# A convolution and attention layer on eight cores: banks, loads and sums of the convolution's head rearranged

**Trace summary.** How to read it: one execution, slowest core, us unless ns; L and a number is a source line. 1 busy time by engine, 2 the same in 40 slices (tenths; PEclk the granted TensorE clock), 3 DMA queues, 4 the chain that set the end, 5 groups by cost and what they waited for, 6 DMA issues and landing times. The chain is left out here.

```text
span 393.4 us, 6399 instructions; the slowest of 8 cores (389.4 to 393.4 us)
## 1 busy us (share of the span) xinstructions
PE 338.5 (86%) x2364; PEld 248.4 (63%) x2364; DVE 262.7 (67%) x638; ACT 167.6 (43%) x284; POOL 111.0 (28%) x134
## 2 busy tenths in 40 slices
PE   3587768988899999997998998999988887798995
PEld 1476668887898887784876664564633586376322
DVE  4799935696857957757877968989930248684023
ACT  2645245342424433432434535555577425922001
POOL 5000157686764243330240121110210016600000
PEclk9889969999899999996999999999999999999999
DMA  6710111100000100001000005926900059829902
GB/s 146 229 35 1 33 33 40 48 1 2 0 2 1 28 0 28 0 2 27 2 0 27 2 2 157 302 103 192 336 35 2 0 161 306 318 73 315 324 39 108
DMA packets 8031, 34.03 MB, mean 87 GB/s; under 512 B 1344, under 2 KB 1984, under 8 KB 4800
## 3 DMA queue, kind: packets, MB, share of 16 engines
q1 hardware_dynamic: 8000, 33.62, 27.2%
HBM read 32.57 MB, written 1.05 MB: 85 GB/s over the span
## 5 line engine op out<-in xcount | busy, mean ns | idle before, releaser
L1192 ACT ACTIVATE ex<-ps 128x512 f32<-128x512 f32 (+1 forms) x136 | 75.0, 586 | 70.9 <-PE ps L847 53.9
L1448 DVE TENSOR_REDUCE mpart<-ps 128x1 f32<-128x512 f32 (+2 forms) x144 | 86.1, 637 | 24.7 <-PE ps L825 23.1
L750 PE MATMUL ps<-cp,w2s 128*128 128x256 f32 (+1 forms) x576 | 90.7, 293 | 4.7 <-DVE p L1403 1.9
L750 PEld LDWEIGHTS ps<-cp,w2s 128*128 128x128 f32 x576 | 80.2, 193 | 12.4 <-issue 5.2
L847 PE MATMUL ps<-qm,kst 128*128 128x512 f32 (+2 forms) x144 | 53.1, 401 | 5.0 <-DVE kst L1429 2.8
L825 PE MATMUL ps<-kst,qst 128*128 128x512 f32 (+2 forms) x144 | 56.4, 411 | 0.7 <-DVE kst L1429 0.6
L750 PE MATMUL ps<-xp,w1s 128*128 128x256 f32 (+1 forms) x252 | 41.8, 319 | 9.0 <-DVE xp L1381 4.0
L750 PEld LDWEIGHTS ps<-xp,w1s 128*128 128x128 f32 x252 | 37.6, 217 | 14.1 <-issue 11.6
L877 PE MATMUL ps<-ex,vs 128*17 128x512 f32 (+2 forms) x288 | 39.2, 575 | 2.9 <-ACT ex L1192 2.9
L847 PEld LDWEIGHTS ps<-qm,kst 128*128 128x128 f32 x144 | 26.4, 191 | 19.6 <-ACT ex L1192 8.5
L606 POOL TENSOR_TENSOR p<-p 128x256 f32<-128x256 f32 x21 | 17.0, 811 | 74.6 <-ACT p L1160 40.7
(11 more groups left out here) (205 smaller groups left out, 541.4 us busy)
## 6 DMA issues: line engine op xcount, KB each, us to landing
wa<-in_f SPq DMA_DIRECT2D x11, 1024.0 KB, 13.6
late<-in_f SPq DMA_DIRECT2D x6, 1024.0 KB, 15.1
xn<-in_x_nat SPq DMA_DIRECT2D x8, 256.0 KB, 3.3
zt<-in_f SPq DMA_DIRECT2D x2, 1024.0 KB, 7.2
T<-in_f SPq DMA_DIRECT2D x2, 1024.0 KB, 7.5
z<-in_f SPq DMA_DIRECT2D x2, 1024.0 KB, 11.3
xi<-in_x_cm SPq DMA_DIRECT2D x6, 320.0 KB, 3.6
T<-in_w SPq DMA_DIRECT2D x1, 1152.0 KB, 11.4
```

The lines of the kernel that those rows point to most:

```text
L750: mm = pe.matmul(acc[:, a, dst, :], w[:, wi, dy, form, lo:lo + C], x[:, xi_, src, form, :], start=(m == wi == xi_ == 0), stop=(m >= HALF - ...
L1192: act.activation(ex[:, n % ESL, 0:w], ring(("exp", g, u))[:, 0:w], ACT.Exp).then_inc(e_out.sem, 1)
L1448: dve.tensor_reduce(mpart[:, g % 2, r, c:c + 1], ring(st)[:, 0:w], AX.X, ALU.max).then_inc(smax.sem, 1)
```

**Starting point.**

| | us |
|---|---|
| median of three runs | 396.55 (396.23 to 397.11) |
| the profiled execution's own time | 395.44 |
| span of its slowest core | 393.4 |
| spans of the eight cores | 389.4 to 393.4 |
| TensorE busy (slowest core) | 338.5 (86%) |
| VectorE busy | 262.7 (67%) |
| ScalarE busy | 167.6 (43%) |
| GpSimd busy | 111.0 (28%) |

**Reference program.**

```python
c1 = conv_same(elu(x), W1, b1)            # x: (4, 64, 64, 128), 3x3, 128 -> 128
c2 = conv_same(c1, W2, b2)                # 3x3, 128 -> 256
a, b = split(c2, 2, axis=-1)
c3 = a * sigmoid(b)
q, k, v = f @ Wq + bq, f @ Wk + bk, f @ Wv + bv     # f = c3 as 4096 tokens; 4, 4 and 16 wide
dot = q @ k.T / sqrt(C // 8)              # strictly causal
e = exp(dot - max(dot)) * mask
atten = (e / (sum(e) + 1e-10)) @ v
x = x + c3 + tile(atten, 8) @ W3 + b3
t = x + (z @ z.T) @ z                     # z = layer norm of x; no softmax
# then expert choice over the tokens: 64 experts, the top 8 tokens of each, 128 -> 512 -> 128, added to t
```

**Modification.**

- The five runs of the head get three pairs of banks, (0, 1), (2, 3) and (4, 6), in turn; the ring of attention takes over the banks that the head used. A run waits for the bank's last user.
- The order of loads is x group 0, W1, x group 1; ScalarE's and VectorE's work on W1 becomes steps of the list, after the first `exp_x` and `elu`.
- VectorE makes the sums of all five runs of the head; GpSimd made those of c2b and c2a.
- The order of the head changes: among others, `forms_c`, `high_c` and `low_c` of group 2 and the preparation of scales and masks stand behind the pixels of c2a, and the first gate ahead of `exp_x`, `elu` and `forms_x` of group 4.
- The gate's second half (times 0.5 plus 0.5) moves from VectorE to ScalarE, for all groups.
- Three steps "room" with a weight of 0.4 give room for convolution chunks beside the first maxima and before the first fold; v of group 1 moves behind the first maximum, v of group 2 one unit later.
- Six products instead of four warm TensorE at the start.

```diff
-WARM_START, WARM_Z, WARM_LIN, WARM, WARM_OUT = 4, 24, 7, 15, 5
+WARM_START, WARM_Z, WARM_LIN, WARM, WARM_OUT = 6, 24, 7, 15, 5
-SUMS_BY_DVE = tuple(("c1", g) for g in range(3))
+SUMS_BY_DVE = (("c1", 0), ("c1", 1), ("c1", 2), ("c2b", 0), ("c2a", 0))
-SLACK = {"negmax": 0.805, ...
+SLACK = {"room": 0.4, "negmax": 0.805, ...
 def attention_steps():
-    out = [("qkv", 0), ("stack", 0), ("v", 0), ("qkv", 1), ("stack", 1), ("v", 1)]
-    out += [("max", 0, r, 0) for r in range(NT)]
-    out += [("negmax", 0), ("fold", 0)]
+    out = [("qkv", 0), ("stack", 0), ("v", 0), ("qkv", 1), ("stack", 1), ("room",)]
+    out += [("max", 0, 0, 0), ("v", 1)] + [("max", 0, r, 0) for r in range(1, NT)]
+    out += [("negmax", 0), ("room",), ("room",), ("fold", 0)]
...
-            beside[g][max(at, int(len(beside[g]) * V_PLACE))].append(("v", g + 2))
+            beside[g][max(at + (g == 0), int(len(beside[g]) * V_PLACE))].append(("v", g + 2))
...
+HEAD_PAIRS = ((0, 1), (2, 3), (4, 6), (0, 1), (2, 3))
 HEAD = [
-    ("load", 0), ("load", 1), ("small_in",), ("load", 2), ("rest_in",), ("load", 3), ("load", 4),
-    ("exp_x", 0), ("w1_own",), ("elu", 0), ("w1_sums",), ("forms_x", 0), ("exp_x", 1), ("w1_low",),
-    ("high_x", 0), ("low_x", 0), ("elu", 1), ("w2_own", 1), ("forms_x", 1),
+    ("load", 0), ("w1_in",), ("load", 1), ("small_in",), ("load", 2), ("rest_in",), ("load", 3), ("load", 4),
+    ("exp_x", 0), ("elu", 0), ("w1_high",), ("forms_x", 0), ("w1_forms",), ("exp_x", 1), ("w1_own",), ("high_x", 0),
+    ("w1_sums",), ("w1_low",), ("low_x", 0), ("elu", 1), ("w2_own", 1), ("forms_x", 1),
     ("high_x", 1), ("w2_own_low", 1), ("low_x", 1), ("small",),
-    ("copy_m", "c1", 0), ("exp_x", 2), ("elu", 2), ("forms_x", 2), ("high_x", 2), ("add_m", "c1", 0), ("pixels", "c1", 0),
+    ("exp_x", 2), ("copy_m", "c1", 0), ("elu", 2), ("forms_x", 2), ("high_x", 2), ("add_m", "c1", 0), ("pixels", "c1", 0),
     ("low_x", 2), ("copy_m", "c1", 1), ("forms_c", 0), ("high_c", 0), ("w2_forms", 1), ("low_c", 0),
-    ("w2_sums", 1), ("add_m", "c1", 1), ("pixels", "c1", 1), ("forms_c", 1), ("copy_m", "c1", 2), ("w2_own", 0),
-    ("w2_sum_low", 1), ("high_c", 1), ("low_c", 1),
-    ("w2_forms", 0), ("exp_x", 3), ("w2_sums", 0), ("add_m", "c1", 2), ("pixels", "c1", 2), ("w2_own_low", 0), ("w2_sum_low", 0),
-    ("elu", 3), ("forms_x", 3), ("copy_m", "c2b", 0), ("add_m", "c2b", 0), ("high_x", 3), ("pixels", "c2b", 0),
-    ("low_x", 3), ("forms_c", 2), ("tanh", 0), ("high_c", 2), ("scales",), ("low_c", 2), ("masks",),
-    ("copy_m", "c2a", 0), ("add_m", "c2a", 0),
+    ("w2_sums", 1), ("add_m", "c1", 1), ("pixels", "c1", 1), ("forms_c", 1), ("copy_m", "c1", 2),
+    ("w2_sum_low", 1), ("high_c", 1), ("low_c", 1), ("w2_own", 0),
+    ("add_m", "c1", 2), ("pixels", "c1", 2), ("w2_forms", 0), ("exp_x", 3), ("w2_sums", 0), ("w2_own_low", 0),
+    ("w2_sum_low", 0), ("copy_m", "c2b", 0), ("elu", 3), ("forms_x", 3), ("high_x", 3), ("add_m", "c2b", 0),
+    ("pixels", "c2b", 0), ("copy_m", "c2a", 0), ("low_x", 3), ("tanh", 0), ("add_m", "c2a", 0), ("pixels", "c2a", 0),
+    ("forms_c", 2), ("high_c", 2), ("scales",), ("low_c", 2), ("masks",),
 ]
...
         if (k, g, part) == ("c1", 3, 1):
-            later(0, ("exp_x", 4), ("elu", 4), ("forms_x", 4))
+            later(0, ("gate", 0), ("exp_x", 4), ("elu", 4), ("forms_x", 4))
...
-        held = {b: (-1, None) for b in RING_BANKS}
+        bank_of_conv, conv_before, last_on = {}, {}, {}
+        for n, key in enumerate(conv_order):
+            run, half = divmod(n, 2)
+            bank = (HEAD_PAIRS[run] if run < HEAD_RUNS else (0, 1))[half]
+            bank_of_conv[key], conv_before[key], last_on[bank] = bank, last_on.get(bank), key
+        held = {b: (-1, last_on.get(b)) for b in RING_BANKS}
...
                 if m == 0:
-                    bank_free(conv_order, 2, cmm_index[(k, g, half)])
+                    last = conv_before[(k, g, half)]
+                    if last:
+                        read, done = read_of(last)
+                        pe.wait_ge(read.sem, read.at(done))
...
             def tanh(g):
                 act.wait_ge(pix_out.sem, pix_out.at(run_index[("c2b", g)]))
                 act.activation(sg, sg, ACT.Tanh, scale=0.5).then_inc(gate_tanh.sem, 1)
+                act.wait_ge(gate_tanh.sem, gate_tanh.at(g))
+                act.activation(sg, sg, ACT.Copy, scale=0.5, bias=0.5).then_inc(gate_half.sem, 1)
...
-            def gate_scale(g):
-                dve.wait_ge(gate_tanh.sem, gate_tanh.at(g))
-                dve.tensor_scalar(sg, sg, 0.5, 0.5, ALU.mult, ALU.add).then_inc(gate_half.sem, 1)
```

More of the change, by code:

```diff
@@ L102 @@
 C_BY_DVE = (0, 1, 2)
-SUMS_BY_DVE = tuple(("c1", g) for g in range(3))
+SUMS_BY_DVE = (("c1", 0), ("c1", 1), ("c1", 2), ("c2b", 0), ("c2a", 0))
 HOLD = {"qk": 4, "v": 0, "fold": 1, "mh0": 1, "mh1": 1, "ct": 0, "gram": 3, "zt": 0}
-SLACK = {"negmax": 0.805, "fold": 0.637, "copy": 0.952, "foldq": 0.595, "mix": 0.397,
+SLACK = {"room": 0.4, "negmax": 0.805, "fold": 0.637, "copy": 0.952, "foldq": 0.595, "mix": 0.397,
          "z": 0.25, "gram": 0.431, "max": 0.376, "exp": 0.144, "qkv": 0.276, "stack": 0.332}
@@ L224, in later @@
         def later(d, *steps):
-            if n + d >= HEAD_RUNS * CHUNKS:
+            if n >= HEAD_RUNS * CHUNKS or steps[0][0] == "load" and n + d >= HEAD_RUNS * CHUNKS:
                 out[min(n + 1 + d, len(runs))] += steps
@@ L317, in program @@
         ps = ctx.enter_context(nc.psum_tensor("ps", [128, 8, 512], F32))
-        cbank = [ps[:, 0, :], ps[:, 1, :]]
         pvbank = ps[:, 5, :]
@@ L542, in conv_bank @@
         def conv_bank(key):
-            return cbank[cmm_index[key] % 2]
+            return ps[:, bank_of_conv[key], :]
         def x_rows(g):
@@ L665, in load_w2 @@
                 sp.dma_start(wb_at[i], f2[:, i, :, :]).then_inc(wb_in[i], 16)
-            load_setup()
             for st in PLAN:
+                if st[0] == "w1_in":
+                    load_setup()
                 if st[0] == "load":
@@ L758, in edges @@
                 return (1 if g == 0 and dy == 0 else 0), (GR - 1 if g == GROUPS - 1 and dy == 2 else GR)
[L760 to L764, removed]
             def c1(g, n):
@@ L1088, in _, with w1_high @@
         def _(act):
-            act.wait_ge(s_w1, 16)
-            act.activation(w1s[:, 0, :, 0, :], w1r[:, :, 0, :], ACT.Copy)
-            act.activation(w1s[:, 0, :, 3, :], w1r[:, :, 2, :], ACT.Copy, scale=-1.0).then_inc(s_w1h, 1)
+            def w1_high():
+                act.wait_ge(s_w1, 16)
+                act.activation(w1s[:, 0, :, 0, :], w1r[:, :, 0, :], ACT.Copy)
+                act.activation(w1s[:, 0, :, 3, :], w1r[:, :, 2, :], ACT.Copy, scale=-1.0).then_inc(s_w1h, 1)
             def w1_sums():
@@ L1208, in turned @@
                 act.activation(zt[:, GT * g:GT * g + GT], ring(("zt", g)), ACT.Copy).then_inc(zt_out.sem, 1)
-            stages = {"w1_sums": w1_sums, "w2_own": w2_own, "w2_sums": w2_sums, "masks": masks_high, "small": small, "ready": ready,
+            stages = {"w1_high": w1_high, "w1_sums": w1_sums, "w2_own": w2_own, "w2_sums": w2_sums, "masks": masks_high, "small": small, "ready": ready,
                       "exp_x": exp_x, "high_x": high_x, "copy_m": copy_m, "high_c": high_c, "tanh": tanh, "qkv": qkv,
@@ L1299, in low_sum, with w1_forms @@
                 ins.then_inc(s_lo, 1)
-            dve.wait_ge(s_w1, 16)
-            make_weights(dve, w1r, w1f, s_w1f)
+            def w1_forms():
+                dve.wait_ge(s_w1, 16)
+                make_weights(dve, w1r, w1f, s_w1f)
             def w1_own():
@@ L1552, in forms_c @@
                     forms_of_c(dve, g)
-            def gate_scale(g):
-                dve.wait_ge(gate_tanh.sem, gate_tanh.at(g))
-                dve.tensor_scalar(sg, sg, 0.5, 0.5, ALU.mult, ALU.add).then_inc(gate_half.sem, 1)
-            stages = {"w1_own": w1_own, "w1_low": w1_low, "add_m": add_m, "w2_forms": w2_forms, "w2_own_low": w2_own_low,
+            stages = {"w1_forms": w1_forms, "w1_own": w1_own, "w1_low": w1_low, "add_m": add_m, "w2_forms": w2_forms, "w2_own_low": w2_own_low,
                       "w2_sum_low": w2_sum_low, "small": small,
-                      "scales": scales, "ready": ready, "w3": w3_sum, "forms_c": forms_c, "tanh": gate_scale, "elu": elu, "forms_x": forms_x,
+                      "scales": scales, "ready": ready, "w3": w3_sum, "forms_c": forms_c, "elu": elu, "forms_x": forms_x,
                       "low_x": low_x, "low_c": low_c, "pixels": pixels, "stack": stack, "max": maxima,
```

**Forecast.** VectorE was taken to bound the head (busy 35.10 of 39.42 us). The first q/k product some 7 us earlier, plus 1 us for room, less 1.5 us given back, made 6.5 us: 390.0 us, range 386.5 to 394.5.

**Effect.** Run time went down by 2.4%.

| | before | after |
|---|---|---|
| median, us | 396.83 (396.23 to 402.1, 4 runs) | 387.18 (386.48 to 388.0, 4 runs) |
| ratio, 95% interval | | 0.9757 (0.9725 to 0.9789) |
| profiled execution's own time, us | 395.44 | 388.0 |
| spans of the eight cores, us | 389.4 to 393.4 | 383.4 to 385.9 |
| mean of these spans, us | 391.4 | 384.65 |

The change takes 9.65 us off, 2.4%. A fourth run of the kernel before, of 402.1 us, has joined the three of its first table; against the median of those three, 396.55 us, it is 9.4 us.

The account below looks back on a forecast made before the run.

Parts of the forecast that it names:

- the first gate runs ahead of the x forms of group 4 on GpSimd: Head's end: gate, first on GpSimd, at about 50.5 us; first q/k product at about 51.5, some 7 us earlier.
- c group 2's work moves behind c2a's pixels: Head's end on VectorE: about 3 us of work moves later, with c2a's pixels put at about 49 us.
- The term for giving back, 1.5 us: Behind the head: 1.5 us taken off the gain, because the work moved later meets a busy GpSimd.
- The room beside the first maxima: Attention start: fills part of the 2.37 us that TensorE waits for the first fold, worth 1 us.
- Less waiting for x and for ScalarE should give about 1 us back: Head, VectorE: fewer waits for x and ScalarE return about 1 us.
- free banks alone are worth little: Head, before 46 us: TensorE would only wait for VectorE's weights and forms instead of its reads; little gain.
- The sums: Head, VectorE: two more sums, each two instructions of 0.42 us, cost about 1.7 us more.

**Why the time fell inside the range, and which steps missed.**

The kernel took 387.18 us where 390.0 (386.5 to 394.5) was forecast; it gained 9.65 us, not 6.5. The main cause of the gain was forecast, but as part of a wider one, and several terms were off. That they came out inside the range is in part luck: one step of the sum earned nothing and more was given back than allowed for, while other parts gained more than was counted.

**The main cause: the first gate runs ahead of the x forms of group 4 on GpSimd.** With only that place put back, the mean span of a core rose from 383.5 to 387.2 us, and TensorE stood 7.11 us before the first q/k product; with only that place changed in the kernel before, the span fell from 391.7 to 389.1 us. That is 2.6 to 3.7 of the 8.2 us by which a core's span fell. The forecast put the first q/k product some 7 us earlier; measured from the first convolution it came about 7 us earlier (42.6–43.4 to 35.7–36.2 us).

**The step "c group 2's work moves behind c2a's pixels" earned nothing.** The forecast counted on c2a's pixels coming at about 49 us (they ended at 47.73) as the reason for the early gate. With the old order of the head's end put back alone, the pixels came 3.6 us later, counted from the first convolution, yet the span was 383.5 us, no longer than with the change (384.1 and 383.5): the gate still ended when GpSimd could begin the x forms. The row of GpSimd's work, not the pixels, was the narrow place.

**The term for giving back, 1.5 us, was too small for the stretch right behind.** The forecast took 1.5 us off because the work moved later meets a busy GpSimd. Of 7 us of lead at the first q/k product 3 to 5 were left at that of group 1. The forecast's reason held for a part: beside the early gate, one of VectorE's forms of c group 2 took 1.54 us instead of 0.42. With the gate put back behind the x forms it took 0.42 us, and both the masks and the x forms of group 4 came 1.4 us earlier, counted from the first convolution. What the forecast left out is ScalarE's order: the masks now stand at the end of its head, behind c group 2's work, and x of group 4 stands behind them. So GpSimd's forms of group 4 started only 0.3 us earlier than in the kernel before (38.5 against 38.8 us from the first convolution), and the first q/k product now waits 2.42 us for the masks. With the old order of the head's end put back alone, these forms started at 37.4 us.

**The room beside the first maxima was mis-sized: 1 us was forecast, 2.4 us was measured** for these steps together with the moved products of v. With the old attention steps put back alone the span rose from 384.1 to 386.5 us (389.7 us in the middle one of its three fastest runs against 387.18). TensorE then waited 1.5 us before the first fold and 2.1 us before the products of v. The forecast counted a part of the first fold's wait, 2.37 us in the kernel before; the products of v, which wait for k's rows, were not counted.

**"Less waiting for x and for ScalarE should give about 1 us back" was too small for the head and had the wrong sign at the start.** From the start of the first x's low part to the end of c2a's pixels, VectorE's idle time fell from 4.32 to 1.21 us in the slowest core; its waits for ScalarE fell from 2.7 to 0.6 us, and that of 1.4 us for GpSimd's sum went. But ahead of that stretch time was lost: x of group 0 arrives 5 us earlier, yet its high part stands on ScalarE behind group 1's x, and the first convolution began at 15.3 to 16.4 us in the mean of a profile's cores, against 13.8 to 15.0 with W1 first. With the old order of loads put back alone the span was 383.1 us, 0.4 to 1.0 us shorter, from six cores only, so that this loss reaches the end is not shown.

**The banks: "free banks alone are worth little" held.** With the one old pair of banks put back alone, the span stayed at 384.1 us and the ratio at 0.9758 (0.9757 with all banks). VectorE paced the head in both.

**The sums:** the forecast charged 1.7 us of VectorE's time for them. With these sums put back on GpSimd alone, c2a's pixels waited 1.31 us for GpSimd, the second fold came 1.5 us later, and the span was 0.4 us longer. So they cost nothing on balance; a gain at the end is not shown, because the whole change's own mean differed by 0.6 us between two chips.

**What was not forecast at all is the spread between cores.** The time is that of the slowest core. In the profiled executions the slowest core was 2.0 us above the mean before (393.4 against 391.4) and 1.25 after (385.9 against 384.65), and at the second fold the cores lay 3.0 us apart before and 0.5 after, counted from the first convolution. Of the 7.44 us between these two executions (395.44 and 388.0 us) the mean span has 6.75 and the spread about 0.75. The other 2.2 us of the 9.65 come from which executions were profiled: the one of the kernel before was shorter than all four of its timed runs, the one after was the longest of its four. What makes the cores differ was not tried.

The parts do not close the account: the gate's place, the attention steps and the sums make 3.7 + 2.4 + 0.4 = 6.5 of the 8.2 us by which the mean span fell on the one chip where both kernels and the gate's place ran together, and the old orders of the head's end and of the loads would, if anything, give 0.4 to 1.6 us back. The rest, some 2 to 3 us, lies in what was not isolated: the halving by ScalarE, the rest of the head's order, the two more warming products, and what the parts do to each other. With the halving and the gate's place both undone, two core spans were 388.7 and 393.0 us against a mean of 387.2 for the place alone, which does not settle it.

**What to carry to other kernels.**

When an engine works in fixed order, look for a step that is ready but stands behind one that waits for something else: moving one 1.3 us gate ahead of forms whose input came 5 us later was the largest part of this gain that the runs isolated (3.7 of 8.2 us of mean span). Three pairs of banks were worth nothing (384.1 us with and without them), because another engine set the pace. A load issued earlier gains nothing while its consumer is queued behind the work on a later load. When work is put off to the end of a busy stretch, check which engine's next step now stands behind it: here x of group 4 came to stand behind the masks.

**What the runs showed of the hardware.**

VectorE and GpSimd slowed each other down. VectorE's form of 128x256 with both inputs in SBUF took 1.54 us (48.25 to 49.79 us) beside the gate on GpSimd (47.89 to 49.51 us), which took 1.62 us instead of 1.26. With the gate put back behind the x forms, the same VectorE instruction took 0.42 us, and the gate 1.26 us. The Trainium skill, page "SBUF — State Buffer", section "Who interferes with whom", states that a VectorE instruction with two SBUF inputs contends with a GpSimd instruction that reads SBUF. The trace agrees: 1.54 against 0.42 us.

TensorE's clock follows its pauses. Before, it stood 3.32 us ahead of c1 of group 3; the granted clock of the 6.09 us behind that (51.81 to 57.90 us) was 0.51, the level of 1.2 GHz, and 27 products took them. After, it stood 0.39 us; the clock of the next 3.18 us (46.33 to 49.51 us) was 1.00, the level of 2.4 GHz, and 24 products took them. The low clock has moved rather than gone: after the change TensorE stands 2.42 us before the first q/k product, and from 52.40 to 56.00 us its clock was 0.53; with the gate put back it stood 7.11 us there, and from 55.85 to 59.80 us its clock was 0.50. The Trainium skill, page "TensorE: Matmul & The Clock Gate", section "What's actually happening", says of the low clock that "the default state is throttled, and activity releases the throttle"; the two traces agree, 0.51 behind the pause of 3.32 us and 1.00 behind that of 0.39.
